# A causal-attention and mixture-of-experts kernel: a planner that looks ahead, score slots of one bank, and part of the last sum on TensorE

**Profiler page.** One profiled execution on the slowest core, in us unless ns is written; L12 is line 12 of the kernel. 1 busy time (PEld: TensorE's weight loads), 2 busy tenths in 40 slices (PEclk: granted clock), 3 DMA queues, 4 the chain that ended last, 5 costly groups with the idle time before them and its releaser, 6 DMA issues.

```text
span 670.2 us, 11947 instructions
## 1 busy us (share of the span) xinstructions
PE 554.6 (83%) x3710; PEld 361.9 (54%) x3710; DVE 453.0 (68%) x967; ACT 346.4 (52%) x759; POOL 304.8 (45%) x461
## 2 busy tenths in 40 slices
PE   4879987999799999899998758699879999999100
PEld 3534443444333455344333247599879999999100
DVE  5164618878585688797795247967656777777593
ACT  2217643456465666475666665346445655665031
POOL 3103333131463233637602791336777776776241
PEclk9869989799899999899996959979999999999655
DMA  3642944000420036313210242345444433331771
GB/s 122 109 73 55 160 133 70 1 1 25 80 99 30 13 48 121 89 45 102 69 54 28 78 136 68 96 132 164 138 125 144 136 117 107 115 125 37 285 279 63
DMA packets 53612, 64.93 MB, mean 97 GB/s; under 512 B 7995, under 2 KB 47310, under 8 KB 53552
## 3 DMA queue, kind: packets, MB, share of 16 engines
q1 hardware_dynamic: 46032, 46.45, 27.3%
q0 software_dynamic: 7104, 17.60, 7.1%
q10 hardware_dynamic: 416, 0.13, 0.1%
HBM read 32.49 MB, written 25.76 MB: 87 GB/s over the span
## 4 chain that ended last, share of the span: by engine, by line
PE 59%; DVE 17%; issue 6%; ACT 6%; POOL 5%; DMA 4%; SPq 0%; POOLq 0%; ACTq 0%; DVEq 0%
PE psH L1764 10%; PE psO L1574 9%; PE psS L1590 9%; PE psT L1559 8%; DVE MX L1262 6%; PE psS L1650 4%; ACT prob L1041 3%; POOL xs_scratch L924 2%; PE psX L1732 2%; PE psG L1775 2%; PE psS L1594 2%; POOL y_scratch L1002 1%; DVE y L1502 1%; PE psS L1674 1%; PE psS L1660 1%
## 5 line engine op out<-in xcount | busy, mean ns | idle before, releaser
L1041 ACT ACTIVATE prob<-psT 128x512 f32<-128x512 f32 (+3 forms) x384 | 161.9, 499 | 88.2 <-PE psT L1559 87.1
L1262 DVE TENSOR_REDUCE MX<-psS 128x1 f32<-128x640 f32 (+6 forms) x176 | 174.3, 1027 | 40.8 <-PE psS L1594 39.3
L1559 PE MATMUL psT<-QS,KS 98*128 98x512 bf16 (+3 forms) x384 | 106.6, 342 | 10.3 <-ACT prob L1041 5.5
L1590 PE MATMUL psS<-KS,QS 96*128 96x512 bf16 (+3 forms) x384 | 104.1, 352 | 9.6 <-DVE MX L1262 7.6
L1002 POOL DMA_INDIRECT y_scratch<-ys,dst x80 | 80.8, 1010 | 37.4 <-POOL dst L995 19.2
L953 POOL TENSOR_SCALAR_AFFINE_SELECT prob<-prob 128x512 f32<-128x512 f32 x64 | 40.6, 636 | 109.6 <-ACT prob L1041 109.2
L1574 PE MATMUL psO<-prob,V 128*32 128x512 f32 (+3 forms) x768 | 84.9, 518 | 6.6 <-POOL prob L953 5.7
L924 POOL DMA_INDIRECT xs_scratch<-x1row,slotu x64 | 65.2, 1019 | 48.1 <-DVE slotu L1354 31.8
L1764 PE MATMUL psH<-wU,xh 128*128 (+1 forms) x384 | 84.1, 342 | 0.7 <-issue 0.7
L1559 PEld LDWEIGHTS psT<-QS,KS 98*128 98x128 bf16 x384 | 34.1, 99 | 68.6 <-ACT prob L1041 43.6
L1590 PEld LDWEIGHTS psS<-KS,QS 96*128 96x128 bf16 x384 | 33.6, 103 | 63.2 <-DVE MX L1262 36.3
(11 more groups left out here) (219 smaller groups left out, 984.9 us busy)
## 6 DMA issues: line engine op xcount, KB each, us to landing
xs<-xs_scratch SPq DMA_DIRECT2D x80, 134.0 KB, 2.2
y<-y_scratch SPq DMA_DIRECT2D x8, 1024.0 KB, 12.2
QS<-qp SPq DMA_DIRECT2D x48, 128.0 KB, 4.5
wU_raw<-in_L_ffn_w_routed_dram SPq DMA_DIRECT2D x32, 176.0 KB, 3.2
xs_scratch<-padrow SPq DMA_DIRECT2D x1, 2144.0 KB
xs_scratch<-padrow SPq DMA_DIRECT2D x16, 134.0 KB
x1row<-in_L_attn_x_dram SPq DMA_DIRECT2D x4, 512.0 KB, 6.4
out_dram<-x1row SPq DMA_DIRECT2D x8, 256.0 KB, 2.1
```

The lines of the kernel that those rows point to most:

```text
L1041: nc.scalar.activation(prob[:, step % NPROB, h, 0:HALF - c0], ps[:, 0:HALF - c0], ACT.Exp).then_inc(s_Tfree, 1)
L1262: nc.vector.tensor_reduce(out=MX[:, heads[0]:heads[-1] + 1, i - TH * q], in_=src, op=ALU.max, axis=AX_X).then_inc(s_Sfree, 1)
L1559: mm(ps[:, 0:HALF - c0], KS[b][:, g, j * P:(j + 1) * P], QS[:, QAT[(k // 2) % NSLOT], g % 2 * G + h, c0:HALF], start=True, stop=True).then ...
L1590: mm(ps[:, e * dist + c:e * dist + c + w], QS[0:ROWS, QAT[(k // 2) % NSLOT], g % 2 * G + h, (i - TH * q) * P:(i - TH * q + 1) * P], KS[b][ ...
```

**Timings so far.**

| | before |
|---|---|
| median of 3 (us) | 671.32 (670.81 to 671.81) |
| profiled execution, its own time / its span (us) | 671.89 / 670.2 |
| mean granted TensorE clock, share of full | 0.905 |
| busy: TensorE / VectorE / ScalarE / GpSimd | 83% / 68% / 52% / 45% of the span |

**Computes.**

```python
q, k, v = x @ wq_w.T + wq_b, x @ wk_w.T + wk_b, x @ wv_w.T + wv_b     # 16 / 4 / 4 heads of 16 channels
q, k = rope(q), rope(k); k, v = repeat(k, 4), repeat(v, 4)
att = einsum('bhqd,bhkd->bhqk', q, k) / 4.0
att = softmax(where(tril, att, -inf))
x = layernorm(x + einsum('bhqk,bhkd->bhqd', att, v) @ cp_w.T + cp_b)
scores = sigmoid(x @ gate_w.T) + gate_b
weights, indices = top_k(scores, 4); weights /= weights.sum(-1)
shared = silu(x @ w1_shared) * (x @ w3_shared) @ w2_shared
routed = sum over the 4 experts e of a token: weight * (silu((x @ w1[e]) * (x @ w3[e])) @ w2[e])
out = layernorm(x + shared + routed)
```

**Patch.** Four things are changed together.

1. The S ring has four slots of one bank (512 columns) instead of two slots of two banks. A row-maximum item now has at most 512 score columns: a long row (queries of the second half) is two items, one of 512 and one of 128 to 512 columns, whose maxima VectorE combines at the end; several heads that shared one item are taken apart. There are 344 such items instead of 176. The score matmuls are the same.
2. `plan()` compares up to three items that can start soon: for each it simulates 4 us of the plan and takes the one with the least weighted sum of engine clocks and work left. Its durations are other ones, the projections of the second batch are a stream of their own behind the output rows, and VectorE may run 6 us behind TensorE, not 1, before more maxima are held back.
3. The loads of the expert weights start when named items of the plan are done, not at named head groups; scatters to the experts are put where GpSimd has room in the model.
4. In the last phase, of each two tiles of 128 tokens VectorE sums one, and TensorE the other: it adds the token's row and its four results in PSUM by five float32 matmuls with the identity, and VectorE's norm statistics and ScalarE's last step read them there. The load of each two tiles is two of 512 KB, not one of 1024 KB.

```diff
 def max_units(q):
     if q:
-        return [(i, (h,), (i + 1) * P, 2 * HALF) for i in range(TH, TT) for h in range(G)]
-    units = [(0, (0, 1, 2, 3), P, P), (1, (0, 1, 2, 3), 2 * P, 2 * P)]
-    for i in (2, 3):
-        units += [(i, (0, 1), (i + 1) * P, HALF), (i, (2, 3), (i + 1) * P, HALF)]
+        return [(i, (h,), c, HALF, c0) for i in range(TH, TT) for h in range(G) for c0, c in ((0, HALF), (HALF, (i + 1) * P - HALF))]
+    units = [(0, (0, 1, 2, 3), P, P, 0)] + [(1, (h, h + 1), 2 * P, 2 * P, 0) for h in (0, 2)]
+    units += [(i, (h,), (i + 1) * P, HALF, 0) for i in (2, 3) for h in range(G)]
     return units
...
-def plan(pace=1.0, lead=4):
+def plan(pace=6.0, far=4.0, slack=0.2, width=3):
...
-        if kind in S_KINDS and len(rings["S"]) >= 2:
-            at_ = max(at_, rings["S"][-2])
+        if kind in S_KINDS and len(rings["S"]) >= 4:
+            at_ = max(at_, rings["S"][-4])
...
-        if k == NK // 2 - lead:
-            ahead += first_items(1)
-        if k == NK // 2 + 1:
-            ahead += later_items(1)
         ahead += [("smax", k, n) for n in range(len(max_units(HEADGROUPS[k][1])))] + [("mrow", k)]
+    prep = first_items(1) + later_items(1)
...
-    streams = [splits, loads, evacs, ahead, pvs, norms, rows, exps]
+    streams = [splits, loads, evacs, ahead, pvs, norms, rows, prep, exps]
...
+    def reach(rank, far):
+        state = kept()
+        until = clock["pe"] + far
+        take(rank)
+        while clock["pe"] < until:
+            found = choices()
+            if not found:
+                break
+            take(found[0][1])
+        score = sum(w * (max(clock[e], clock["pe"]) + left[n]) for n, (e, w) in enumerate((("pe", 1.0), ("act", 0.1), ("dve", 0.2))))
+        back(state)
+        return score
+    while True:
+        found = choices()
+        if not found:
+            break
+        near = [c for c in found if c[0] <= found[0][0] + slack][:width]
+        best = near[0]
+        if len(near) > 1:
+            best = min(((reach(c[1], far), c) for c in near))[1]
+        take(best[1])
...
-        psS = pb("psS", [P, 2, 2 * HALF], F32, att)
+        psS = pb("psS", [P, 4, HALF], F32, att)
...
                     if n == len(max_units(q)) - 1:
                         dve.wait_ge(s_Sfree, S_NO[item])
-                        mx = MX[:, :, :].rearrange("p h i -> p (h i)")
+                        mx = MX[:, 0, :, :].rearrange("p h i -> p (h i)")
+                        if q:
+                            link(nc.vector.tensor_tensor(mx, mx, MX[:, 1, :, :].rearrange("p h i -> p (h i)"), ALU.max))
...
             def token_sums(n):
-                i = slice(2 * n, 2 * n + 2)
-                dve.wait_ge(s_y4[n], 16)
+                i = 2 * n
+                dve.wait_ge(s_y4a[n], 16)
                 link(nc.vector.tensor_tensor(y4[:, i, 0:2, :], y4[:, i, 0:2, :], y4[:, i, 2:4, :], ALU.add))
                 link(nc.vector.tensor_tensor(y4[:, i, 0, :], y4[:, i, 0, :], y4[:, i, 1, :], ALU.add))
                 link(nc.vector.tensor_tensor(x1[:, i, :], x1[:, i, :], y4[:, i, 0, :], ALU.add))
-                for t in range(2):
-                    last = nc.vector.bn_stats(st2[:, t, :], x1[:, 2 * n + t, :])
+                nc.vector.bn_stats(st2[:, 0, :], x1[:, i, :])
+                dve.wait_ge(s_sum, n + 1)
+                last = nc.vector.bn_stats(st2[:, 1, :], sum_bank(n))
...
-                        for c in range(0, cols, HALF):
-                            w = min(HALF, cols - c)
-                            mm(ps[:, e * dist + c:e * dist + c + w],
-                               QS[0:ROWS, QAT[(k // 2) % NSLOT], g % 2 * G + h, (i - TH * q) * P:(i - TH * q + 1) * P],
-                               KS[b][0:ROWS, g, c:c + w], start=True, stop=(c + w < cols))
-                        d = e * dist + i * P
-                        last = mm(ps[:, d:d + P], ident_b[:, :], mask_b[:, :], start=False, stop=True)
+                        last = mm(ps[:, e * dist:e * dist + cols],
+                                  QS[0:ROWS, QAT[(k // 2) % NSLOT], g % 2 * G + h, (i - TH * q) * P:(i - TH * q + 1) * P],
+                                  KS[b][0:ROWS, g, c0:c0 + cols], start=True, stop=not masked)
+                        if masked:
+                            d = e * dist + cols - P
+                            last = mm(ps[:, d:d + P], ident_b[:, :], mask_b[:, :], start=False, stop=True)
...
+            pe.wait_ge(s_y0, NPAIR)
+            pe.wait_ge(s_y1, NPAIR)
+            for n in range(NSHP):
+                mm(sum_bank(n), ident[:, :], x1[:, 2 * n + 1, :], start=True, stop=False)
+            for n in range(NSHP):
+                pe.wait_ge(s_y4b[n], 16)
+                for k in range(TOPK):
+                    last = mm(sum_bank(n), ident[:, :], y4[:, 2 * n + 1, k, :], start=False, stop=(k == TOPK - 1))
+                last.then_inc(s_sum, 1)
```

More of the change, by code:

```diff
@@ L124, in span @@
     if kind == "xT":
-        return 0.25, 0.5, 0
+        return 0.44, 0.48, 0
     if kind == "proj":
-        return 1.0, 0.69, 0.75
+        return 1.72, 0.59, 0.67
     if kind == "v":
@@ L131, in span @@
         q = HEADGROUPS[item[1]][1]
-        i, heads, n, _ = max_units(q)[item[2]]
-        extra = 0.6 if item[2] == len(max_units(q)) - 1 else 0
-        return len(heads) * (n / 2400 + 0.065), 0, (len(heads) * n + 90) / 960 + extra
+        i, heads, n, _, c0 = max_units(q)[item[2]]
+        extra = 0.7 if item[2] == len(max_units(q)) - 1 else 0
+        return len(heads) * (n / 2400 + (0.062 if c0 + n == (i + 1) * P else 0.009)), 0, (len(heads) * n + 65) / 960 + extra
     if kind == "mrow":
-        return 0.1, 0, 0.2
+        return 0.15, 0, 0.3
@@ L137, in span @@
     if kind in ("st", "pv"):
         n = HALF - exp_steps(HEADGROUPS[item[1]][1])[item[2]][1]
-        return (n / 2400 + 0.01, n / 1400 + 0.13, 0) if kind == "st" else (n / 1200 + 0.11, 0, 0)
+        return (n / 2400 + 0.003, n / 1200 + 0.05, 0) if kind == "st" else (n / 600 + 0.145, 0, 0)
     if kind == "rank":
         return 0.5, 0, 1.6 if item[1:] != (B - 1, NHALF - 2) else 5.6
-    return {"wT": (1.5, 0.7, 0), "split": (0, 0.62, 0), "evac": (0, 0.6, 0), "norm": (0.45, 0, 0.75), "yT": (0.25, 0.37, 0),
-            "cp": (0.55, 0, 1.35), "ln": (0, 0, 0.43), "x1T": (0.25, 0.37, 0), "gate": (1.9, 0, 0.25),
+    return {"wT": (1.5, 0.7, 0), "split": (0, 0.51, 0), "evac": (0, 0.48, 0), "norm": (0.44, 0, 0.65), "yT": (0.22, 0.27, 0),
+            "cp": (0.86, 0, 1.2), "ln": (0, 0, 0.35), "x1T": (0.22, 0.27, 0), "gate": (1.76, 0, 0.25),
@@ L144, in span, with last_exp @@
             "route": (0, 0.26, 3.4), "list": (0.25, 0, 0.75), "kload": (0, 0, 0), "qload": (0, 0, 0)}[kind]
+def last_exp(k):
+    return ("st", k, len(exp_steps(HEADGROUPS[k][1])) - 1, G - 1)
 def weight_units():
[L150 to L159, removed]
-def plan(pace=1.0, lead=4):
+    after = {("wA", 0, 3): [("evac", 0)]}
+    units = [("wA", 3 * c, min(3 * c + 3, NX)) for c in range(6)]
+    units += [("wB", 3 * c, min(3 * c + 3, NX)) for c in range(6)]
+    units += [("wU", e) for e in range(10)]
+    projected = [("split", B - 1, m, half) for m in range(KC + 1) for half in range(NHALF)] + [("v", B - 1), ("wT", 3)]
@@ L165, in plan @@
+    after[("wB", 0, 3)] = projected
+    after[("wU", 1)] = [("kload", B - 1, half) for half in range(NHALF)]
+    after[("wU", 2)] = [("pv", NK // B - 1, len(exp_steps(1)) - 1)]
+    after[("wU", 5)] = [("qload", s) for s in range(NK // 2)]
+    after[("wU", 7)] = [("pv", 11, len(exp_steps(HEADGROUPS[11][1])) - 1)]
+    after[("wU", 9)] = [("pv", 13, len(exp_steps(HEADGROUPS[13][1])) - 1)]
+    return [(u, after.get(u, [])) for u in units]
+def plan(pace=6.0, far=4.0, slack=0.2, width=3):
     seq, done = [], {}
-    loads_at, background, parts, lows, scatters = weight_units(), [], [], [], []
+    background, parts, lows, scatters = weight_units(), [], [], []
@@ L281, in put @@
         end += HOP
+        if kind in ("split", "cp") or kind == "st" and item[3] == G - 1 and exp_steps(HEADGROUPS[item[1]][1])[item[2]][2]:
+            while scatters and max(clock["pool"], scatters[0][0]) + 1.05 <= end + 0.2:
+                scatter()
         if kind == "split":
@@ L297, in put, with scatter @@
         seq.append(item)
[L298 to L301, removed]
+        if kind == "rank":
+            scatters.extend((end, ("scat",) + item[1:] + (n,)) for n in range(TH * TOPK))
+    def scatter():
+        at_, item = scatters.pop(0)
+        seq.append(item)
+        clock["pool"] = max(clock["pool"], at_) + 1.05
     def behind(last):
         busy = clock["pe"]
-        if background and (last or clock["sp"] <= busy):
-            u = background.pop(0)
+        if background and (last or clock["sp"] <= busy and len(parts) < 3
+                           and all(done.get(n, busy + 1.0) <= busy for n in background[0][1])):
+            u = background.pop(0)[0]
             if u == ("wB", 0, 3):
@@ L328, in behind @@
```

(103 more changed lines are left out.)

**Outcome.** New time over old: 0.921, so faster.

| | before | after |
|---|---|---|
| median (us) | 671.1 | 618.1 |
| ratio after / before | | 0.921 (0.920 to 0.922) |
| profiled execution, its own time / its span (us) | 671.89 / 670.2 | 615.57 / 613.8 |
| mean granted TensorE clock | 0.905 | 0.962 |
| attention, 30 us to the first up-projection (us) | 367.9 | 321.2 |

The change takes 53 us off. The stages, cut where the first matmul into psH and the last one into psY start, say where: 46.7 us in the attention, 1.8 us in the experts, 7.9 us in the last sums (56.4 us together, since the two profiled executions differ by a little more than the medians).

The account below looks back on a forecast made before the run. The prediction took TensorE, with VectorE close behind, as nearest to a bound in the attention, and VectorE's chain as setting the end. 671.3 - 7 (attention) - 7 (last sums) = 657 us, range 640 to 673 us.

Parts of the forecast that it names:

- a third of TensorE's idle time as the gain: Attention: ring and look-ahead order win 7 us, a third of some 25 us of TensorE idle time, by estimate.
- the bound itself: Attention: TensorE's idle time, at most about 3 us of 30, some 25 us over the phase, limits the gain.
- The price of the split maxima: Attention: each of 168 splits costs VectorE about 0.16 us, 27 us in all, which still fits, in one stretch only just.
- attacks on the same idle time: Attention: the four-deep ring and the look-ahead order both cut TensorE's idle time, 7 us counted for them together.
- strongest counter-case: Attention: 20 us of extra reductions exposed, no gain from order, 7 us from the end: 684 us; slower had chance 0.16.
- The last sums: Final phase: VectorE's chain sets the end; halving its additions saves 1.0 us a pair, 8 us in all, 7 counted.
- TensorE's four sums of a pair: Last sums: they take 1.7 us at 0.43 us per matmul, inside the about 2.9 us VectorE still needs.
- The case held out for it: Last sums: TensorE's clock stays at half after idle time; 3.4 us a pair bounds the chain, 4 us won.

**Why the prediction was wrong.**

The prediction had the direction right (657 us, faster) and the size wrong: 618.1 us, below its range of 640 to 673 us. It counted 7 us for the attention and 7 us for the last sums; the attention gave 46.7 us, the last sums 7.9 us.

**The main cause.** In the attention TensorE stands still less: its idle time fell from 40.5 to 16.6 us, 23.9 us, and its busy time for the same matmuls from 327.4 to 304.6 us, 22.8 us, for the larger part because more of them ran at full clock. What brought this about is four slots for scores instead of two (PSUM buffers in which TensorE leaves scores for VectorE's maxima) together with a plan that lets VectorE fall up to 6 us behind TensorE. Either half alone does little or harm. The ring of four slots alone took 680.4 us against 671.6 us before. The new planner and new last sums with the two old slots took 658.7 us, and the attention gained 5 us of it. The ring in the old planner, with only the allowed lead raised from 1 to 6 us, took 659.6 us, with the attention 27 us shorter than before and 38 us shorter than with the ring alone. The whole change with the lead put back to 1 us took 646.1 us, 28 us more than after. With two slots of 512 columns it took 708.7 us, so it is not the smaller item that helps. Two slots of 1024 columns and four of 512 have the same room: at the same room, what helped is how many finished items can wait between the engines.

Each of these kernels is one order of the work, and two settings of the look-ahead that nothing tells apart beforehand differ by 26 us. The effect of the slots (41 us with two large ones, 91 us with two small ones) and the 38 us of the longer lead in the old planner stand above that; the 28 us of the lead in the new planner do not. The longer lead with the old slots was run only together with the new planner.

All ten kernels, by the length of the attention from 30 us to the first up-projection (one profiled execution each):

| kernel | attention (us) | TensorE idle (us) | granted clock | VectorE's waits for scores (us) |
|---|---|---|---|---|
| after | 321.2 | 16.6 | 0.96 | 10.3 |
| after, look-ahead of 2 us | 333.5 | 21.0 | 0.94 | 13.2 |
| before, ring and lead of 6 us | 340.8 | 26.4 | 0.96 | 13.0 |
| after, look-ahead of 6 us | 342.2 | 29.1 | 0.94 | 27.0 |
| after, no look-ahead | 348.3 | 26.8 | 0.95 | 4.2 |
| after, lead of 1 us | 351.1 | 34.8 | 0.93 | 24.5 |
| after, two old slots | 362.8 | 43.2 | 0.93 | 41.3 |
| before | 367.9 | 40.5 | 0.91 | 39.3 |
| before, ring alone | 378.4 | 44.4 | 0.91 | 25.7 |
| after, two small slots | 413.0 | 59.2 | 0.86 | 69.0 |

The stage goes with TensorE's idle time, about 2 us for each of it. It goes less well with VectorE's waits for scores: they are shortest without look-ahead, where the attention takes 348.3 us. So the mutual wait over the slots is not the whole mechanism. TensorE's matmuls waited for a slot 7.6 us before and 0.4 us after, 7 of the 23.9 us; one wait for ScalarE at the end of the attention fell by 5.7 us, and the old planner with ring and longer lead kept it (6.5 us); the rest is spread over waits for exponents, masks, maxima and DMA. Which part of the change ended those is open. The Trainium skill, Perfetto Trace Analysis, Optimization Strategy, says that the same gap repeating on the engine that should be saturated can mean too little PSUM for the next tile, by buffer count or tile size; this trace agrees as to the count, for a part of the gaps (19 waits of TensorE's matmuls for a slot before, 2 after).

**The step that failed: a third of TensorE's idle time as the gain.** The prediction took TensorE's idle time, 1.4 to 3.2 us of each 30, as the most that the ring and the order could win, put that at 25 us, and counted 7. First, there was more of it, 40.5 us over the whole attention, and it went down by 23.9 us, not by 7. Second, the bound itself left out the clock. Before, TensorE was granted 0.91 on average over the attention; after, in all the 30 us windows from 60 to 330 us but one, 1.00. The busy time of the same matmuls fell by another 22.8 us, of which the clock explains an estimated 12 to 15 us (TensorE was busy 51.2 us at the lower clock before, 21.0 us after, at 1.7 to 2 times the price); the rest is not explained. Whoever bounds a gain by an engine's idle time must add what its slow stretches cost where they come and go with the idle time, as in the table.

**The price of the split maxima was mis-sized.** The prediction charged 27 us of VectorE for 168 more reductions, at 0.16 us each, from the mean durations (1.222 and 0.692 us); this was its reason to count little of the gain, though its sum did not subtract it. The durations did grow by about 24 us (344 x 595 ns less 176 x 1027 ns), but VectorE's busy time in maxima only from 174.3 to 181.8 us, and its busy time over the whole attention from 248.6 to 252.9 us: the records of reductions that follow each other overlap, so part of the mean duration of one is not time of the engine. The price was 4 to 8 us in the kernel after. With the ring alone it was 10 us in maxima (184.7 us) and 13 us over the attention (262.0 us).

**Ring and plan were added, but they need each other.** The prediction named both as attacks on the same idle time, without asking whether the old plan could use the ring. If the ring's 9 us of loss and the 13 us that the rest of the change won simply added up, the kernel would take 668 us, not 618. The prediction's strongest counter-case, 684 us with VectorE's extra work exposed, comes close to the time of the ring alone (680.4 us), but by luck and not by that mechanism: VectorE was no bottleneck there (262 us busy of 378 in the attention) and still waited 25.7 us for scores, and allowing it a longer lead, with the same reductions, took 21 us off.

**What looking ahead gave.** With look-ahead the planner simulates some us of the plan for each of up to three candidates before it takes one. With it off and all else as after the kernel took 648.6 us, with 2, 4 and 6 us of it 627.5, 618.1 and 644.4 us. So the kernel after has about 30 us from its order, but most of that is this one order: 6 us of look-ahead lose 26 of them. The runs do not settle how much looking ahead brings as such. The new durations, streams and placing of scatters were not tried alone. With the ring and the longer lead they gave the attention nothing by themselves (378 us to the first up-projection without looking ahead, 371 us with the old planner), but the expert stage kept its 224 us with them, where the old planner's scatters, late on GpSimd, made it 238 us; with 6 us of look-ahead it took 232 us all the same.

**The last sums came out as predicted, with an error in one term.** Predicted: 7 us, up to 8, with VectorE's chain still setting the end at about 2.9 us a pair. Measured: 46.8 to 38.9 us, 7.9 us, at 2.86 us a pair. The prediction put TensorE's four sums of a pair at 1.7 us, four times 0.43 us; they took 2.01 us. Two errors nearly cancel in that: the 0.43 us were read from a stretch (385 to 398 us) in which the clock was 0.54, and they are the price of an instruction, of which a float32 matmul has two. So a pair needs eight, at 0.25 us each at full clock. The case held out for it, TensorE's clock staying at half, did not come: the clock read 1.00 from 574.9 to 604.7 us.

**What to carry to other kernels.**

Where two engines wait for each other in turn over a ring of buffers, look at the depth and at whatever decides how far one may run ahead, both at once: a deeper ring in an order that never fills it gave +9 us here, and the two together -53 us with the new order. Smaller buffers at the same count were worse here, not better (two slots of 512 columns: 709 us, of 1024: 659 us). And time a list scheduler's settings on the chip one by one: neighbours with nothing to tell them apart differed here by 26 us.

**What the runs showed of the hardware.**

TensorE's granted clock went with its idle time. In the attention it was 0.91 on average with 40.5 us of idle time, and 0.96 with 16.6 us; in the kernel with two small slots, with 59 us of idle time (413.0 less 353.8 us), 0.86. The levels behind such means are 1.2 and 2.4 GHz: before, from 385.9 to 399.6 us, with TensorE busy 6.56 us of 13.70, the clock read 0.50, the lower level; from 399.6 to 423.2 us, with TensorE busy 20.62 us of 23.60, it read 1.00. The Trainium skill, TensorE: Matmul & The Clock Gate, What's actually happening, says that the throttled state is the default and that activity releases it; these rows agree as to the second, and no run here shows the first. An instruction of a 128x256 float32 matmul took 0.43 us at the lower level (1.71 us for four) and 0.25 us at the full one (2.01 us for eight).

Back-to-back reductions from PSUM overlap in the records: 344 of them at 595 ns mean make 205 us, in 181.8 us of busy time. The Trainium skill, Perfetto Trace Analysis, Optimizing Scalar/DVE Operations, says that the last part of an instruction's recorded time overlaps with the next instruction; the row agrees. The Trainium skill says in the same section that breaking up an instruction can help where an engine that isn't full makes others wait; here that held only with more slots (four of 512 columns 618 us, two of 512 709 us, two of 1024 659 us).
